# Fourteen instead of eleven scaled sums per group go over ScalarE's copies and GpSimd's additions, through four buffers instead of two

**Trace summary.** The page is one execution under the profiler, slowest core; times in us unless marked ns, Lnnn a source line. Parts: engine busy times, 40 slices in busy tenths (PEclk is TensorE's granted clock), DMA queues, the critical chain, the costliest instruction groups (busy, mean ns, idle before and its releaser), DMA issues. The chain is left out here.

```text
span 1052.2 us, 18953 instructions
## 1 busy us (share of the span) xinstructions
PE 777.7 (74%) x5998; PEld 701.2 (67%) x5998; DVE 850.4 (81%) x1468; ACT 511.1 (49%) x1145; POOL 678.9 (65%) x729
## 2 busy tenths in 40 slices
PE   0545547777787786687696778666249999999998
PEld 0545336666676675576585667565139999999998
DVE  7996249999999999999999999998685565565652
ACT  2101267755765666656566566743005443354431
POOL 4863135775876965967858768773246677787773
PEclk9999969898897898997897997988659999999999
DMA  4011101000001001001001000000213423433311
GB/s 140 1 42 42 41 1 31 1 1 24 29 1 40 14 2 51 1 1 51 2 10 40 0 10 30 2 20 1 100 30 126 125 87 122 143 87 131 109 56 29
DMA packets 36563, 46.68 MB, mean 44 GB/s; under 512 B 14118, under 2 KB 27324, under 8 KB 36226
## 3 DMA queue, kind: packets, MB, share of 16 engines
q1 hardware_dynamic: 28994, 32.94, 9.7%
q0 software_dynamic: 6912, 12.66, 4.0%
q10 hardware_dynamic: 576, 0.13, 0.1%
HBM read 33.57 MB, written 11.81 MB: 43 GB/s over the span
## 5 line engine op out<-in xcount | busy, mean ns | idle before, releaser
L988 DVE TENSOR_TENSOR_SCAN hs<-da,h,bank 128x256 f32<-128x256 f32 x512 | 338.9, 720 | 9.8 <-PE bank L1192 6.8
L1210 PE MATMUL bank<-ident,hs 128*128 128x128 f32 x1024 | 165.2, 310 | 111.8 <-DVE yt L1003 108.6
L1210 PEld LDWEIGHTS bank<-ident,hs 128*128 128x128 f32 x1024 | 132.6, 159 | 141.5 <-DVE hs L988 117.4
L835 ACT ACTIVATE da<-dt,neg_a 128x256 f32<-128x256 f32 x512 | 216.7, 503 | 8.6 <-issue 8.5
L724 POOL TENSOR_SCALAR bx<-dtxt,bc 128x512 f32<-128x512 f32 x256 | 185.8, 742 | 10.6 <-ACT dtxt L943 8.6
L1192 PE MATMUL bank<-ident,bx 128*128 128x128 f32 x1024 | 158.3, 307 | 3.9 <-POOL bx L724 3.9
L1192 PEld LDWEIGHTS bank<-ident,bx 128*128 128x128 f32 x1024 | 139.9, 162 | 6.5 <-issue 3.8
L1789 PE MATMUL bank<-w2s,hts 128*112 128x256 f32 x1152 | 139.3, 281 | 0.0
L1789 PEld LDWEIGHTS bank<-w2s,hts 128*112 128x112 f32 x1152 | 135.4, 175 | 0.1
L1774 PE MATMUL bank<-xes,w1s 128*128 128x306 f32 (+1 forms) x768 | 117.0, 314 | 5.2 <-DVE xes L1615 5.2
L1774 PEld LDWEIGHTS bank<-xes,w1s 128*128 128x128 f32 x768 | 115.6, 192 | 5.5 <-issue 5.5
(11 more groups left out here) (257 smaller groups left out, 1154.9 us busy)
## 6 DMA issues: line engine op xcount, KB each, us to landing
w<-in_c_fc SPq DMA_DIRECT2D x8, 1024.0 KB, 5.4
w<-in_c_proj SPq DMA_DIRECT2D x8, 1024.0 KB
k_scr<-k_sb SPq DMA_DIRECT2D x8, 256.0 KB, 2.5
x_res<-xn SPq DMA_DIRECT2D x8, 256.0 KB, 2.3
k_res<-k_in SPq DMA_DIRECT2D x8, 256.0 KB, 2.3
out<-h SPq DMA_DIRECT2D x8, 256.0 KB, 2.5
xt_scr<-xt SPq DMA_DIRECT2D x8, 256.0 KB, 2.3
k_in<-k_scr SPq DMA_DIRECT2D x60, 32.0 KB, 2.2
```

The costliest lines, as they stand in the source:

```text
L835: ins = a(da[:, n % 4, k, :], dt[:, s, k, :], ACT.Exp, scale=neg_a[:, k, n:n + 1])
L988: ins = v.tensor_tensor_scan(hs[:, n % 2, k, :], da[:, n % 4, k, :], bank[2 * (n % 2) + k // 2][:, (k % 2) * GT:(k % 2 + 1) * GT], h0[:, k ...
L1210: last = nc.tensor.transpose(bank[4 + c][:, k * P:(k + 1) * P], hs[:, n % 2, k, c * P:(c + 1) * P], ident[:, :])
```

**Timings so far.**

- median of 3 runs: 1049.27 us (1048.73 to 1051.35)
- the profiled execution's own time: 1054.05 us
- its span: 1052.2 us
- VectorE busy in the span: 850.4 us (81%)
- TensorE busy: 777.7 us (74%)
- GpSimd busy: 678.9 us (65%)
- ScalarE busy: 511.1 us (49%)
- mean granted clock of TensorE: 0.903

**Computes.**

```python
dA = jnp.exp(jnp.einsum('bld,dn->bldn', dt, A))
dBx = jnp.einsum('bld,bln,bld->bldn', dt, Bs, xc)
def step(h, inp):
    dA_t, dBx_t, C_t = inp
    h = dA_t * h + dBx_t
    y_t = jnp.einsum('bdn,bn->bd', h, C_t)      # the sum over the 16 states n
    return (h, y_t)
_, ys = jax.lax.scan(step, h0, ...)
y = jnp.moveaxis(ys, 0, 1) + D * xc
y = y * jax.nn.silu(z)
```

**Change tried.**

`APART` gets the states 4, 8 and 12, so that it holds 1 to 14, and `cy` gets four buffers instead of two. In each of the 8 groups, three scale-and-adds of VectorE on the second half become three ScalarE copies and three GpSimd additions. `NAP`, `NY1` and `NYP`, the counts that semaphores are compared with, follow: 14, 2 and 13 instead of 11, 5 and 10. The copy may now run up to four additions ahead instead of two.

```diff
-            cy = sa("cy", [P, 2, DI])
+            cy = sa("cy", [P, 4, DI])
...
-            APART = (1, 2, 3, 5, 6, 7, 9, 10, 11, 13, 14)
+            APART = tuple(range(1, 15))
             NAP = len(APART)
             NY1, NYP = NS - NAP, NAP - 1
...
                         i = APART.index(n)
                         pool.wait_ge(cy_ready, NAP * g + i + 1)
                         wait(pool, yp_added, NYP * g + i - 1)
-                        g_.tensor_tensor(yp[:, s, :], yp[:, s, :], cy[:, i % 2, :], ALU.add).then_inc(yp_added, 1)
+                        g_.tensor_tensor(yp[:, s, :], yp[:, s, :], cy[:, i % 4, :], ALU.add).then_inc(yp_added, 1)
...
                         if i == 0:
                             dst = yp[:, s, :]
                         else:
-                            wait(act, yp_added, NYP * g + max(i - 2, 0))
-                            dst = cy[:, i % 2, :]
+                            wait(act, yp_added, NYP * g + max(i - 4, 0))
+                            dst = cy[:, i % 4, :]
                         a(dst, bank[5][:, :], ACT.Copy, scale=bc[:, s, 1, n + 1 + NS:n + 2 + NS]).then_inc(cy_ready, 1)
```

**Estimate beforehand.** The prediction took VectorE to bound the kernel where the change acts: 17.4 us taken off it, less 2 us for delays and the first and last group, gives 15.4 us and 1034 us, with 1030 to 1042 us for 8 in 10.

**After the run.** New time over old: 0.994, so faster.

The changed kernel takes 1043.42 us (median of 5 runs, 1040.88 to 1045.72) against 1049.27 us before: a ratio of 0.994, 95% interval 0.9917 to 0.9962. It is 5.9 us faster, well short of the 15.4 us that were forecast.

The account below looks back on a forecast made before the run.

Parts of the forecast that it names:

- VectorE bounds the scans, so what is taken off it shortens them nearly one for one: VectorE, busy 568 of 600 us among the scans: taking off 24 scale-and-adds of 0.724 us should save 17.4 us.
- ScalarE has room for 24 copies: ScalarE, busy 371 of 600 us: 24 copies of 0.685 us add 16 us, to about 387, and fit.
- Step 5 is tight on ScalarE, but slack takes the delay: State 4's copy ahead of the silu table load delays silus and z projection some 2.3 us; slack absorbs most.
- The strongest way to the other side: ScalarE's late silus hold TensorE every step 5, delaying scans of steps 6, 7: 34 us, near 1066; slower: 0.05.
- GpSimd has room for 24 additions: GpSimd, busy 417 of 600 us: 24 additions of 1.29 us add 31 us, to about 448, and fit.
- 2 us set aside for all that slack doesn't take: Over all groups, 2 us of loss for delay that slack doesn't take and for the first and last group.
- The buffers should matter little: Four `cy` buffers matter little, since copies before waited for TensorE's transposes and not for GpSimd; no size given.

**Why the direction was right and the size wrong.**

The forecast was 1034 us, with 1030 to 1042 us as its range. The kernel took 1043.4 us: 5.9 us faster than before instead of 15.4 us. Below, a step is the stretch from VectorE's first scan instruction of one state to that of the next, 16 steps in each of the 8 groups, and step durations are means over the six middle groups of a profile.

The main cause of the outcome: the three sums taken off VectorE in each group shortened three steps by 0.65 us each, and GpSimd's addition for state 4 landed on VectorE's convolution and made it 0.77 us longer, so that a third of the gain and more was given back. With that addition moved one step later in GpSimd's order, and nothing else altered, the kernel took 1039.8 us and 0.9882 of the time before (0.9859 to 0.9905), where the changed kernel stands at 0.994 (0.9917 to 0.9962) and, run again, at 0.9938.

- **VectorE bounds the scans, so what is taken off it shortens them nearly one for one: right.** The steps that lost a sum went from 7.60 to 6.95, from 5.00 to 4.36 and from 3.87 to 3.21 us. A sum's duration is 0.724 us and its place in the chain 0.65 us, because the starts of neighbouring instructions overlap a little. Over all eight groups the three steps lost 15.4 us and not 17.4, a small error.
- **ScalarE has room for 24 copies: right.** With the copies kept and the new additions left out the kernel took 1035.7 us, 0.984 of before.
- **Step 5 is tight on ScalarE, but slack takes the delay: right.** ScalarE's new copy was forecast to push the silus and TensorE's projection behind them (L1250) back by 2.3 us. Counted from the start of step 4, that projection began 2.3 to 2.6 us later in four of the six middle groups and 3.6 to 3.9 us later in two. Steps 5, 6 and 7 took 6.95, 3.21 and 4.34 us; only the sum is missing from them. The strongest way to the other side, 34 us by this delay, did not come about at all.
- **GpSimd has room for 24 additions: the step that failed.** It compared GpSimd's busy time with its capacity, 417 of 600 us and 31 us more, and took an engine that is not full as free to load. The addition of state 4 costs VectorE time without making it wait. All 96 convolution instructions together took 66.7 us instead of 60.5 us, which shows in no wait and in no idle time, only in the mean duration of these instructions, 734 ns instead of 670 ns. The profile before already had the sign: six convolution instructions took 4.47 us where an addition fell on them and 3.49 us where none did. The kernel before with one scratch addition put at the same place, and nothing else changed, became slower by 0.56% (0.29 to 0.83), with a convolution of 67.9 us; with a memset there instead it stayed at 0.9996 of its time.
- **2 us set aside for all that slack doesn't take: too small, 8.4 us in the profiled pair.** Step 4 costs 0.77 us in each of the six middle groups and 1.1 us in the first group, 5.7 us together. Step 1 costs 2.7 us in all: GpSimd comes late to the merge of the two halves, and TensorE waited 6.2 us for it, a wait that the kernel before didn't have. 2.0 us of it is in the fourth and the sixth group, where step 1 took 5.6 and 5.2 us instead of 4.4. Each is the first of a loop iteration, and ahead of its merge GpSimd stood idle for 2.9 and 3.6 us; the reason for these idle times isn't shown. Without the new additions step 1 is at 4.38 us, as before. So 15.4 - 5.7 - 2.7 is 7.0 us. Step 8 was 1.2 us shorter in all, and nothing shows that this comes from the moved work: TensorE, at a granted clock of 0.50, held VectorE up there in four middle groups before and in one after. 0.7 us went in other steps, and the stretch of the scans became 7.5 us shorter. The medians differ by 5.9 us. In the second profile of the changed kernel that stretch was 568.8 us, only 3.9 us shorter than before, so single executions differ by some us.
- **The buffers should matter little: not tried by itself.** But the kernel before, with its two buffers, was slowed in the same place by a scratch addition, so the collision doesn't need the four buffers.

Why the addition slows the convolution: each of the convolution's instructions reads two tensors in SBUF (`xin` and `cv`) and takes 0.48 us undisturbed. The one that began 0.23 us after GpSimd's addition took 1.36 us and ended 0.27 us after it. The Trainium skill says in "SBUF — State Buffer", section "Who interferes with whom", that a VectorE instruction with two SBUF inputs contends with a GpSimd instruction that reads SBUF, "not with one that only writes it". The runs agree: the addition stretches the convolution, the memset of 0.95 us in its place does not, and VectorE's scale-and-adds, with one input in PSUM, keep their 722 ns beside the additions. The Trainium skill says in "SBUF — State Buffer", section "Summary: rules for kernel authors", that of such a pair the second one to issue is blocked until the first finishes. The stretched instruction, which started second and ended just behind the addition, agrees. The price therefore hangs on where an addition falls. Those of states 8 and 12 fall beside scans and sums that read PSUM, and steps 9 and 13 keep their full gain.

Two SBUF inputs are not the only case. With the addition of state 4 moved one step later, the addition of state 6 began just ahead of a VectorE normalisation, which has one input tensor in SBUF and writes to SBUF. The normalisation took 1.29 to 1.33 us instead of 0.72 to 0.83 us in the changed kernel (and 0.41 us where GpSimd was idle), and it ended 0.15 us behind the addition in each of the six middle groups. That kernel therefore kept a cost of 0.5 us a group.

What stays open: with state 4 left to VectorE, and states 8 and 12 moved, the kernel took 0.9884 of the time before (0.9857 to 0.991). The steps of the middle groups explain 2.4 us of the difference to the changed kernel, and the ratios say 5.9 us with a wide interval.

**What to carry to other kernels.**

Before moving work to an engine with idle time, look at what the bounding engine runs at the moments when the new work will run, which may be steps ahead of its place in the program, and whether both read SBUF at once. In this kernel an idle gap of GpSimd beside a convolution with two SBUF inputs was not free, and neither was one beside a normalisation from SBUF to SBUF; beside scans and scale-and-adds that read PSUM it was free. After such a change compare the mean duration of every group on the bounding engine, not only the waits, for this cost appears in no wait.

**What the runs showed of the hardware.**

A GpSimd addition of 128x512 f32 (1.3 us) that meets a run of VectorE instructions with two SBUF inputs lengthens the run by 0.7 to 1.0 us: 3.49 to 4.18 us in the changed kernel, about 3.5 to 4.5 us with the scratch addition. GpSimd pays much less: most such additions take 1.26 to 1.44 us, two in the repeat of the changed kernel 1.5 us, where others take 1.26 us. A GpSimd memset of 128x1024 f32 (0.95 us) at the same place lengthens nothing. In the kernel before, a single one of these VectorE instructions (128x256 f32) takes 0.48 us with nothing on GpSimd, 1.38 us where an addition falls on it, and 0.85 us on average beside GpSimd's `bx` instructions (128x512 f32, from SBUF to SBUF).

A VectorE normalisation of 128x256 f32 from SBUF to SBUF takes 0.41 us with GpSimd idle. It takes 0.72 to 0.84 us in step 8 of the profiled pair and 1.29 to 1.33 us where it starts 0.1 us into an addition, and in all these cases it ends 0.15 us behind GpSimd's instruction. VectorE's scans, with one input in PSUM, take 0.72 us beside an addition and without one.
